# Four heads' subtraction on GpSimd, a folded normalisation, a re-ordered attention step and a grouped last combine in a four-layer gated block

## The chip, the cores and the metric

The kernel runs on one core of one Trainium2 chip. The metric is the device time of one execution in microseconds (us). Three runs of the kernel before took 1787.92, 1788.48 and 1791.66 us.

The core's engines each work off their own queue in order: TensorE (PE, with its weight loads as PEld), VectorE (DVE), ScalarE (ACT), GpSimd (POOL) and SyncE (SP, which issues DMAs). They wait for each other by semaphores alone.

## The reference, cut to what matters

x is 64 x 64 tokens of width 128, the context has the same shape. Four layers, each with a cross attention and a feed-forward part, both added through a gate:

```python
x = x + tanh(g_xattn[0]) * L0_xattn(layernorm(x), ctx, ctx, mask, ...)      # 16 heads of 8
x = x + tanh(g_ffn[0])   * L0_ffn(layernorm(x), ...)                        # 16 experts, top 1
x = x + tanh(g_xattn[1]) * L1_xattn(layernorm(x), ctx, ctx, side, side, ..) # 16 heads of 8
x = x + tanh(g_ffn[1])   * L1_ffn(layernorm(x), ...)                        # ternary weights
x = x + tanh(g_xattn[2]) * L2_xattn(layernorm(x), ctx, ...)                 # one head
x = x + tanh(g_ffn[2])   * L2_ffn(layernorm(x), ...)                        # 8 experts, top 2
x = x + tanh(g_xattn[3]) * L3_xattn(layernorm(x), ctx, ...)                 # linear attention
x = x + tanh(g_ffn[3])   * L3_ffn(layernorm(x), ...)                        # 8 experts, top 2
```

A 16-head attention is `softmax(q k^T / sqrt(8) + bias) v` per head, where the bias is the mask (layer 0) or twice a side bias per head plus one of 64 x 64 (layer 1). The feed-forward part of layer 1 is

```python
h = gelu(x @ ternary(W_fc).T)
h = (h - mean(h)) * rsqrt(var(h) + eps) * ln_w + ln_b
y = h @ ternary(W_proj).T
```

## The kernel before, in words

All 4096 tokens stay in SBUF as 32 tiles of 128 tokens (`core.x`), and the context stays there transposed (`ctxT`). The layers follow each other in phases with a barrier of all engines between them: l0a (16-head attention and router), l0e, l0c (experts and their combination), l1a (16-head attention), l1f (ternary feed-forward), l2a (attention and router), l2e, l2c, l3a, l3e, l3c, and a last phase that stores x. Inside a phase each engine runs its own loop over steps, written by hand: the order of the calls in that loop is the order of its queue, and a call for tile i+2 works two tiles ahead.

**The 16-head attentions** (`attention16`). A tile holds two batches of 64 tokens. POOL's `spread` multiplies the transposed keys `kT` with the pattern `own`, which gives `kbd`, keys for four heads side by side (L311); its `side_add` (l1a only, L320) adds the common bias to the side bias that a DMA brought; its `shifted` adds a constant row to x (L327). PE's `scores` writes 64 queries x 2 by 16 x 64 keys as 128 x 1024 into PSUM (`ps_s`, L386). DVE's `masked` adds the mask or the side bias in place in PSUM (L542 or L546), `maximum` takes 16 maxima `mx` (L553), `centred` subtracts them and writes `s2` to SBUF (L561). ACT's `exponent` makes `p` (L489). PE transposes it in two halves (`turn_p`, L401), ACT copies each (L497), PE multiplies with the values (L413), DVE normalises (L570, L573), PE turns and projects the output (L421, L427), DVE adds it to x (L581). In one step, ACT runs `exponent(i+1)`, `outputs(i)`, `turned_x(i+4)`, `turned(i+1)`, `projected(i+4, i+2)` (which writes `qT` and `kT` of tile i+4, L474 and L476, and the values of i+2), `normalised(i+5)`; POOL runs `side_add(i+3)`, `spread(i+4)`, `shifted(i+4)`, and in l0a the router's prefix, statistics and scatter, once for four tiles. `ps_s` is single: the next tile's scores wait until `centred` has read it.

**The ternary feed-forward part** (`ternary_ffn`). For each tile PE turns x and makes 512 hidden values, ACT applies gelu, DVE takes statistics, POOL takes the root, DVE normalises (`inner`), PE turns the 512 columns and multiplies with `w_out`, and adds the constant row `shift` by a product of one row with ones (L1500). DVE adds the gated result to x.

**Attention of layer 2** (`attention1`). A step holds four tiles (8 steps). The router for the same tiles is woven in: statistics, `normalise`, `turn`, `turned`, `logits`, `read`, `choose`, `prefix`, `positions` (L965, L967), `slots`, then indirect DMAs by POOL.

**The last combine** (`combine`, L1293) fetches two expert rows for each token, in groups of eight tiles; DVE adds both, weighted, to x (L1346, L1354) and takes statistics of x (L1359). Then `store_x` (L617) stores all of x in one DMA.

## Time and profile before

| | us |
|---|---|
| runs | 1787.92, 1788.48, 1791.66 |
| profiled execution, device time | 1785.92 |
| its span | 1784.1 |
| l0a | 28 to 290 |
| l1a | 390 to 572 |
| l1f | 572 to 700 |
| l2a | 700 to 886 |
| l3c and store | 1742 to 1784 |

The span runs from the first to the last instruction in the trace, and the device time has 1.8 us around it. PE is busy for 70% of the span, DVE for 57%, ACT for 38%, POOL for 43%. All these are means over stages that are bound by different things, so each stage has to be read by itself: a step of the stage is looked at in the timeline, and the wait that ends last in it is what bounds it. Of TensorE the profile gives the granted clock: 1.00 is 2.4 GHz and 0.50 is 1.2 GHz. A row of the timeline is the start, the duration, the engine, the line, the operation with output and inputs, shapes, and, in brackets, for how long the engine had been idle before and what released it. The profile leaves the numbers out of the names of tiles (`s2` stands as `s`).

### The profile page before, as it was taken

Reading aid. Unit: us, or ns where it says so; the run is one execution under the profiler, and the core shown is the slowest. Engines: PE = TensorE matmul, PEld = TensorE weight load, DVE = VectorE, ACT = ScalarE, POOL = GpSimd, SP = SyncE. Lnnn points to the kernel's source line nnn. Section 1 sums busy time; section 2 is a strip of 40 time slices with the busy share of each in tenths; the row PEclk is TensorE's granted clock in tenths of the full one; section 3 lists DMA queues with packets and bytes.
Section 4 is the critical chain, followed back from the end, with each engine's and each line's share of the span. In section 5 each row is a group of like instructions: output and inputs, shape, how many; then the busy total and the mean of one; then the engine's idle time right before and its main releaser. Section 6 shows DMA issues by size and latency. Waiting matters only on the chain. (4 is left out here: it accounts for less than half of the span.)

```text
span 1784.1 us, 36467 instructions
## 1 busy us (share of the span) xinstructions
PE 1254.2 (70%) x11820; PEld 999.8 (56%) x11820; DVE 1009.0 (57%) x3037; ACT 675.4 (38%) x1574; POOL 769.6 (43%) x1000
## 2 busy tenths in 40 slices
PE   3888864918886997545189980178888854999980
PEld 2766653916664564334177870156666643888860
DVE  3877751258887666554422226768888841444435
ACT  2765531317885343323033330035455421222220
POOL 1345544517773113534434440045777762333330
PEclk9998876958998899765599995599999976999995
DMA  4322103633331002000176753100000002222205
GB/s 125 110 88 84 57 14 104 185 108 103 108 108 37 1 0 61 16 25 33 65 195 197 200 146 97 37 1 2 14 17 18 17 27 77 74 63 75 60 26 141
DMA packets 155861, 129.96 MB, mean 73 GB/s; under 512 B 21162, under 2 KB 133564, under 8 KB 155712
## 3 DMA queue, kind: packets, MB, share of 16 engines
q1 hardware_dynamic: 144448, 106.98, 21.1%
q0 software_dynamic: 11264, 21.07, 3.5%
q8 instruction: 85, 1.39, 0.3%
q14 instruction: 64, 0.52, 0.1%
HBM read 89.77 MB, written 40.57 MB: 73 GB/s over the span
## 5 line engine op out<-in xcount | busy, mean ns | idle before, releaser
L1284 POOL DMA_INDIRECT l_rows_out<-l3e_y,l3e_target x80 | 77.7, 971 | 176.1 <-DVE l3e_y L1271 164.0
L1238 ACT ACTIVATE l3e_sT<-l3e_ps_h 128x256 f32<-128x256 f32 x160 | 61.3, 383 | 178.2 <-PE l3e_ps_h L1208 150.8
L1284 POOL DMA_INDIRECT l_rows_out<-l2e_y,l2e_target x80 | 77.7, 971 | 115.9 <-DVE l2e_y L1269 95.6
L1257 DVE TENSOR_TENSOR l3e_hT<-l3e_sT,l3e_ps_h 128x256 f32<-128x256 f32 x160 | 67.3, 421 | 99.0 <-ACT l3e_sT L1238 97.4
L1235 ACT ACTIVATE l2e_hT<-l2e_ps_h,l2e_b 128x256 f32<-128x256 f32 x160 | 66.0, 473 | 110.7 <-PE l2e_ps_h L1203 103.1
L1207 PE MATMUL l3e_ps_h<-l3e_xT,l3e_w 128*128 128x256 f32 x320 | 100.8, 397 | 4.9 <-DVE l3e_xT L1248 0.6
L1000 POOL DMA_INDIRECT l_rows_in<-l2a_rt_rows,l2f_slot x64 | 62.6, 978 | 81.7 <-ACT l2a_rt_rows L855 64.3
L1208 PE MATMUL l3e_ps_h<-l3e_xT,l3e_w 128*128 128x256 f32 x320 | 96.1, 382 | 0.0
L1217 PE MATMUL l2e_ps_y<-l2e_w,l2e_hT 128*128 128x128 f32 x640 | 79.5, 277 | 0.1
L1203 PE MATMUL l2e_ps_h<-l2e_xT,l2e_w 128*128 128x256 f32 x320 | 77.7, 386 | 0.7 <-DVE l2e_xT L1248 0.6
L1217 PE MATMUL l3e_ps_y<-l3e_w,l3e_hT 128*128 128x128 f32 x640 | 78.0, 275 | 0.0
L1217 PEld LDWEIGHTS l2e_ps_y<-l2e_w,l2e_hT 128*128 128x128 f32 x640 | 75.4, 193 | 0.7 <-issue 0.5
L320 POOL TENSOR_TENSOR l1a_side<-l1a_side,l1a_neg 128x1024 f32<-128x1024 f32 x32 | 75.7, 2364 | 0.0
L1217 PEld LDWEIGHTS l3e_ps_y<-l3e_w,l3e_hT 128*128 128x128 f32 x640 | 74.7, 192 | 0.1
L311 POOL TENSOR_TENSOR l0a_kbd<-l0a_kT,l0a_own 128x512 f32<-128x512 f32 x32 | 33.2, 1037 | 93.1 <-ACT l0a_kT L476 93.0
L1000 POOL DMA_INDIRECT l_rows_in<-l3a_rt_rows,l3f_slot x64 | 64.5, 1008 | 19.2 <-issue 14.0
L1207 PEld LDWEIGHTS l3e_ps_h<-l3e_xT,l3e_w 128*128 128x128 f32 x320 | 53.6, 192 | 27.2 <-DVE l3e_hT L1257 20.1
L1208 PEld LDWEIGHTS l3e_ps_h<-l3e_xT,l3e_w 128*128 128x128 f32 x320 | 61.5, 192 | 8.6
L1203 PEld LDWEIGHTS l2e_ps_h<-l2e_xT,l2e_w 128*128 128x128 f32 x320 | 58.8, 194 | 7.8 <-issue 1.0
L1457 POOL TENSOR_TENSOR l1f_rs<-l1f_ve,l1f_half 128x1 f32<-128x1 f32 x32 | 17.6, 550 | 103.9 <-DVE l1f_ve L1578 103.9
L2013 PE MATMUL l3a_ps_ym<-l3a_wout,l3a_lob 128*128 128x128 f32 x8 | 2.0, 438 | 84.2 <-DVE l3a_wout L2256 84.2
L1248 DVE COPY l2e_xT<-l2e_ps_x 128x256 f32<-128x256 f32 x40 | 17.0, 424 | 77.5 <-PE l2e_ps_x L1193 56.3
(528 smaller groups left out, 3737.6 us busy)
## 6 DMA issues: line engine op xcount, KB each, us to landing
l2e_w<-in_L_ffn_w SPq DMA_DIRECT2D x80, 256.0 KB
l1a_side<-in_fside_Bx16xSxS SPq DMA_DIRECT2D x32, 512.0 KB, 3.6
l0e_w<-in_L_ffn_w SPq DMA_DIRECT2D x32, 256.0 KB
l_rows_in<-l0a_fill_rows SPq DMA_DIRECT2D x14, 528.0 KB, 2.7
l_rows_out<-l0a_fill_rows SPq DMA_DIRECT2D x12, 512.0 KB
l3e_w<-in_L_ffn_W SPq DMA_DIRECT2D x24, 256.0 KB
l2e_rows<-l_rows_in SPq DMA_DIRECT2D x40, 132.0 KB
l3e_rows<-l_rows_in SPq DMA_DIRECT2D x40, 132.0 KB
```

What stands on the lines that cost most here:

```text
L311: pool.tensor_tensor(kbd[:, t % 2, :, :, :], kT[:, :, :].unsqueeze(2).broadcast_to([P, 2, HG, S]), own[:, :].unsqueeze(1).unsqueeze(3).bro ...
L320: pool.tensor_tensor(buf, buf, neg[:, t, :].unsqueeze(1).broadcast_to([P, H16, S]), ALU.add).then_inc(s["side_ready"], 1)
L1000: pool.indirect_dma_start(out=r.rows_in, out_offset=bass.IndirectOffsetOnAxis(ap=r.slot[:, k, t:t + 1], axis=0), in_=self.rows[:, t, k, :] ...
L1203: nc.tensor.matmul(ps_h[f][:, 0:CHUNK], w1[:, k, f * P:(f + 1) * P], xT[:, b, :], start=True, stop=True).then_inc(h_ps, 1)
L1207: nc.tensor.matmul(ps_h[f % 2][:, 0:CHUNK], w1[:, k, f * P:(f + 1) * P], xT[:, b, :], start=True, stop=True)
L1208: nc.tensor.matmul(ps_h[2 + f % 2][:, 0:CHUNK], w3[:, k, f * P:(f + 1) * P], xT[:, b, :], start=True, stop=True).then_inc(h_ps, 1)
L1217: last = nc.tensor.matmul(ps_y[a][:, 0:D], hT[:, b, f, a * P:(a + 1) * P], w2[:, k, f, :], start=(f == 0), stop=(f == FC - 1))
L1235: nc.scalar.activation(hT[:, b, f, :], ps_h[f][:, 0:CHUNK], act_func, **bias).then_inc(h_ready, 1)
L1238: nc.scalar.activation(sT[:, f % 2, :], ps_h[f % 2][:, 0:CHUNK], act_func).then_inc(s_ready, 1)
L1257: nc.vector.tensor_tensor(hT[:, b, f, :], sT[:, f % 2, :], ps_h[2 + f % 2][:, 0:CHUNK], ALU.mult).then_inc(h_ready, 1)
L1284: pool.indirect_dma_start(out=r.rows_out, out_offset=bass.IndirectOffsetOnAxis(ap=target[:, c % 2, a:a + 1], axis=0), in_=y[:, c % 2, a, : ...
L1457: pool.tensor_tensor(rs[:, k, :], ve[:, k, :], half[:, :], ALU.pow).then_inc(s["rs_ready"], 1)
```

## The change

In both 16-head attentions the masked scores go to a new SBUF tile `s1` (in `order` and profile they read as `s`, like `s2`), so that the next tile's scores wait for `masked` alone. DVE's `centred` subtracts the maxima for twelve heads; a new POOL operation `centred_group` does it for the other four (128 x 256). `exponent` waits for both. `masked` of the next tile waits for both readers of `s1`.

In the ternary part the normalisation goes into the weights: `w_out` is scaled by the gate and has its column means subtracted, the gelu's values are transposed as they are, and the result is scaled by the root when it is added to x. The constant row is added by POOL (`shifted`) and the product of one row is gone. The loop that was rolled is written out.

In layer 2's attention the router's calls stand elsewhere in the step, and the relu of the context is ACT's. The last combine and the store become one phase, `combine_and_store`, with three engines and groups of four tiles, without statistics.

```diff
--- before.py
+++ after.py
...
+            def centred_group(t):
+                if not is_tile(t):
...
+                pool.wait_ge(s["max_ready"], t + 1)
+                reused(pool, s["p_ready"], t)
+                n = H16 - HG
+                pool.tensor_tensor(s2[:, n:H16, :], s1[:, G - 1, :].rearrange("p (h k) -> p h k", k=S),
+                                   mx[:, n:H16].unsqueeze(2).broadcast_to([P, HG, S]), ALU.subtract).then_inc(s["s2_pool"], 1)
...
             for i in range(-5, LAST):
                 side_add(i + 3)
                 spread(i + 4)
                 shifted(i + 4)
+                centred_group(i + 2)
...
-                reused(pe, s["s2_ready"], t)
+                reused(pe, s["masked"], t)
...
+                act.wait_ge(s["s2_pool"], t + 1)
                 reused(act, s["pT_ps"], 2 * t)
...
                 if not is_tile(t):
                     return
                 dve.wait_ge(s["s_ps"], t + 1)
+                reused(dve, s["s2_ready"], t)
+                reused(dve, s["s2_pool"], t)
                 if side is None:
-                    at = scored.rearrange("p g (h k) -> p g h k", k=S)
-                    V.tensor_tensor(at, at, neg[:, t, :].unsqueeze(1).unsqueeze(1).broadcast_to([P, G, HG, S]), ALU.add
-                                    ).then_inc(s["masked"], 1)
+                    V.tensor_tensor(s1[:, :, :].rearrange("p g (h k) -> p g h k", k=S), scored.rearrange("p g (h k) -> p g h k", k=S),
+                                    neg[:, t, :].unsqueeze(1).unsqueeze(1).broadcast_to([P, G, HG, S]), ALU.add).then_inc(s["masked"], 1)
                 else:
                     dve.wait_ge(s["side_ready"], t + 1)
-                    V.scalar_tensor_tensor(out=scored, in0=side_buf[:, t % SIDE, :, :], scalar=2.0, in1=scored,
+                    V.scalar_tensor_tensor(out=s1[:, :, :], in0=side_buf[:, t % SIDE, :, :], scalar=2.0, in1=scored,
                                            op0=ALU.mult, op1=ALU.add).then_inc(s["masked"], 1)
 
             def maximum(t):
...
-                                mx[:, :].rearrange("p (g h) -> p g h", g=G).unsqueeze(3).broadcast_to([P, G, HG, S]), ALU.subtract
-                                ).then_inc(s["s2_ready"], 1)
+                n = H16 - HG
+                V.tensor_tensor(s2[:, 0:n, :], s1[:, 0:G - 1, :].rearrange("p g (h k) -> p (g h) k", k=S),
+                                mx[:, 0:n].unsqueeze(2).broadcast_to([P, n, S]), ALU.subtract).then_inc(s["s2_ready"], 1)
...
+            for g in range(NG):
+                at = slice(g * GROUP, (g + 1) * GROUP)
+                for k in (1, 0):
+                    sp.dma_start(got[:, k, at, :], tiles[k, :, at, :]).then_inc(rows_arrived[g], 16)
+            x_tiles = flat(out).rearrange("(n p) d -> p n d", p=P)
+            for g in range(NG):
+                at = slice(g * GROUP, (g + 1) * GROUP)
+                sp.wait_ge(x_ready, (g + 1) * GROUP)
+                sp.dma_start(x_tiles[:, at, :], core.x[:, at, :]).then_inc(stored, 16)
...
+            for t in range(NT):
+                if t % GROUP == 0:
+                    act.wait_ge(rows_arrived[t // GROUP], 32)
+                nc.scalar.activation(part[:, t, :], got[:, 1, t, :], ACT.Copy, scale=r.weight[:, 1, t:t + 1]).then_inc(scaled, 1)
...
+        def _(pool):
+            for t in range(NT):
+                pool.wait_ge(scaled, t + 1)
+                pool.tensor_tensor(core.x[:, t, :], core.x[:, t, :], part[:, t, :], ALU.add).then_inc(added, 1)
...
+        def _(dve):
+            for t in range(NT):
+                if t % GROUP == 0:
+                    dve.wait_ge(rows_arrived[t // GROUP], 32)
+                dve.wait_ge(added, t + 1)
+                nc.vector.scalar_tensor_tensor(out=core.x[:, t, :], in0=got[:, 0, t, :], scalar=r.weight[:, 0, t:t + 1], in1=core.x[:, t, :],
+                                               op0=ALU.mult, op1=ALU.add).then_inc(x_ready, 1)
...
                 pool.wait_ge(s["ve_ready"], t + 1)
-                reused(pool, s["hn_ready"], t - 1)
+                reused(pool, s["x_ready"], t - 1)
...
+                pool.wait_ge(s["shift_ready"], 1)
+                pool.wait_ge(s["xn_ready"], t + 1)
+                pool.tensor_tensor(core.x[:, t, :], core.x[:, t, :], shift[:, :], ALU.add).then_inc(s["x_shifted"], 1)
...
+            for f in range(FC):
+                last = nc.tensor.matmul(ps_y[1][:, 0:D], ones[:, :], w_out[:, f, :], start=(f == 0), stop=(f == FC - 1))
+            last.then_inc(s["col_ps"], 1)
...
             def turn_h(t, k):
-                pe.wait_ge(s["hn_ready"], t + 1)
+                pe.wait_ge(s["h_ready"], t + 1)
...
-                    nc.tensor.matmul(ps_y[k][:, :], hT[:, k, f * P:(f + 1) * P], w_out[:, f, :], start=(f == 0), stop=False)
-                nc.tensor.matmul(ps_y[k][:, :], core.ones[:, :], shift[:, :], start=False, stop=True).then_inc(s["y_ps"], 1)
-
-            def step(t, k):
+                    last = nc.tensor.matmul(ps_y[k][:, :], hT[:, k, f * P:(f + 1) * P], w_out[:, f, :], start=(f == 0), stop=(f == FC - 1))
+                last.then_inc(s["y_ps"], 1)
+
+            for t in range(-3, NT + 1):
+                k = t % 2
                 turn_x(t + 2, k)
                 turn_h(t, k)
                 hidden(t + 2, k)
                 project(t, k)
-            steps(pe, step)
...
+            dve.wait_ge(s["quantised"], 3)
+            V.tensor_scalar(w_out[:, :, :], w_out[:, :, :], core.gates[:, gate:gate + 1], None, ALU.mult).then_inc(s["gated"], 1)
             dve.wait_ge(s["shift_ps"], 1)
-            V.tensor_copy(shift[:, :], ps_y[0][0:1, 0:D]).then_inc(s["shift_ready"], 1)
+            V.tensor_scalar(shift[:, :], ps_y[0][:, 0:D], core.gates[:, gate:gate + 1], None, ALU.mult).then_inc(s["shift_ready"], 1)
+            dve.wait_ge(s["col_ps"], 1)
+            dve.wait_ge(s["gated"], 1)
+            V.scalar_tensor_tensor(out=w_out[:, :, :], in0=ps_y[1][:, 0:D].unsqueeze(1).broadcast_to([P, FC, D]), scalar=-1.0 / F, in1=w_out[:, :, :],
+                                   op0=ALU.mult, op1=ALU.add).then_inc(s["folded"], 1)
...
+                reused(dve, s["rs_ready"], t - 1)
                 V.tensor_scalar(ve[:, k, :], mv[:, k, 1:2], LN_EPS, None, ALU.add).then_inc(s["ve_ready"], 1)
-
-            @for_tile
-            def inner(t, k):
-                dve.wait_ge(s["rs_ready"], t + 1)
-                reused(dve, s["hT_ps"], t - 1)
-                V.tensor_scalar(hn[:, k, :], h[:, k, :], mv[:, k, 0:1], rs[:, k, :], ALU.subtract, ALU.mult).then_inc(s["hn_ready"], 1)
...
             def residual(t, k):
                 dve.wait_ge(s["y_ps"], t + 1)
-                V.scalar_tensor_tensor(out=core.x[:, t, :], in0=ps_y[k][:, :], scalar=core.gates[:, gate:gate + 1],
+                dve.wait_ge(s["rs_ready"], t + 1)
+                dve.wait_ge(s["x_shifted"], t + 1)
+                V.scalar_tensor_tensor(out=core.x[:, t, :], in0=ps_y[k][:, :], scalar=rs[:, k, :],
                                        in1=core.x[:, t, :], op0=ALU.mult, op1=ALU.add).then_inc(s["x_ready"], 1)
...
-            def step(t, k):
-                inner(t + 1, 1 - k)
-                normalise(t + 3, 1 - k)
-                residual(t - 1, 1 - k)
-                variance(t + 2, k)
-            steps(dve, step)
+            for t in range(-3, NT + 1):
+                normalise(t + 3, (t + 1) % 2)
+                residual(t - 1, (t - 1) % 2)
+                variance(t + 2, t % 2)
...
             for i in range(-3, NSTEP + 2):
                 scores(i + 1)
-                router.turn(pe, i - 1, ps_r)
                 project_context(i + 3)
+                router.positions(pe, i - 2, ps_l[:, 256:512])
                 turn_p(i)
                 turn_x(i + 2)
-                router.logits(pe, i - 1, ps_l)
                 values(i)
                 project(i + 2)
-                router.positions(pe, i - 1, ps_l[:, 256:512])
+                router.logits(pe, i - 1, ps_l)
+                router.turn(pe, i, ps_r)
...
+            def context(c):
...
+                act.wait_ge(s["c_ps"], c + 1)
+                reused(act, s["s_ps"], c - 1)
+                nc.scalar.activation(yp[:, c % 2, :], ps_c[:, :], ACT.Relu, bias=b[:, :]).then_inc(s["yp_ready"], 1)
...
             for i in range(-3, NSTEP + 2):
-                router.turned(act, i - 1, ps_r)
                 turned(i)
                 turned_x(i + 2)
                 exponent(i + 1)
                 projected(i + 2)
+                context(i + 3)
                 router.normalise(act, i)
+                router.turned(act, i, ps_r)
...
             for i in range(-3, NSTEP + 2):
                 softmax(i + 1)
-                context(i + 3)
                 if i == -2:
                     masks()
+                router.slots(dve, i - 2, ps_l[:, 256:512])
+                residual(i)
+                router.statistics(dve, i, s["summed"])
                 router.read(dve, i - 1, ps_l)
-                residual(i)
                 router.choose(dve, i - 1)
                 router.prefix(dve, i - 1)
-                router.statistics(dve, i, s["summed"])
-                router.slots(dve, i - 1, ps_l[:, 256:512])
...
-        combine(nc, core, "l3c", r)
+        combine_and_store(nc, core, "l3c", r, out)
```

On POOL, in the middle of l1a, two steps of before (`side` is the side bias, `kbd` the spread keys):

```order
L320 TENSOR_TENSOR l1a_side<-l1a_side,l1a_neg 128x1024
L311 TENSOR_TENSOR l1a_kbd<-l1a_kT,l1a_own 128x512
L327 TENSOR_TENSOR x<-x,l1a_shift 128x128
L320 TENSOR_TENSOR l1a_side<-l1a_side,l1a_neg 128x1024
L311 TENSOR_TENSOR l1a_kbd<-l1a_kT,l1a_own 128x512
L327 TENSOR_TENSOR x<-x,l1a_shift 128x128
```

and of after, where `centred_group` (L336) stands at the end of the step:

```order
L321 TENSOR_TENSOR l1a_side<-l1a_side,l1a_neg 128x1024
L312 TENSOR_TENSOR l1a_kbd<-l1a_kT,l1a_own 128x512
L328 TENSOR_TENSOR x<-x,l1a_shift 128x128
L336 TENSOR_TENSOR l1a_s<-l1a_s,l1a_mx 128x256
L321 TENSOR_TENSOR l1a_side<-l1a_side,l1a_neg 128x1024
L312 TENSOR_TENSOR l1a_kbd<-l1a_kT,l1a_own 128x512
```

The subtraction for tile i+2 stands behind the spreading of the keys of tile i+4.

On PE, a step in the middle of l2a before (`ps_s` scores, `ps_r` the router's turned rows, `ps_c` and `ps_p` projections, `ps_t` turned probabilities, `ps_l` logits and positions, `ps_o` output):

```order
L1702 MATMUL l2a_ps_s<-l2a_yp,l2a_xp 128x128 x4
L871 MATMUL l2a_ps_r<-ident,l2a_rt_rows 128x128 x4
L1676 MATMUL l2a_ps_c<-ctxT,l2a_wT 128x512
L1711 MATMUL l2a_ps_t<-ident,l2a_p 128x128 x4
L1684 MATMUL l2a_ps_x<-ident,l2a_xn 128x128 x4
L890 MATMUL l2a_ps_l<-l2a_rt_wg,l2a_rt_xT 128x8 x4
L1722 MATMUL l2a_ps_o<-l2a_cx,l2a_pT 128x128 x4
L1692 MATMUL l2a_ps_p<-l2a_xnT,l2a_wT 128x512
L965 MATMUL l2a_ps_l<-l2a_rt_member,l2a_rt_before 128x32
L967 MATMUL l2a_ps_l<-l2a_rt_running,l2a_rt_ones 128x32
```

and after:

```order
L1756 MATMUL l2a_ps_s<-l2a_yp,l2a_xp 128x128 x4
L1730 MATMUL l2a_ps_c<-ctxT,l2a_wT 128x512
L1017 MATMUL l2a_ps_l<-l2a_rt_member,l2a_rt_before 128x32
L1019 MATMUL l2a_ps_l<-l2a_rt_running,l2a_rt_ones 128x32
L1765 MATMUL l2a_ps_t<-ident,l2a_p 128x128 x4
L1738 MATMUL l2a_ps_x<-ident,l2a_xn 128x128 x4
L1776 MATMUL l2a_ps_o<-l2a_cx,l2a_pT 128x128 x4
L1746 MATMUL l2a_ps_p<-l2a_xnT,l2a_wT 128x512
L942 MATMUL l2a_ps_l<-l2a_rt_wg,l2a_rt_xT 128x8 x4
L923 MATMUL l2a_ps_r<-ident,l2a_rt_rows 128x128 x4
```

The positions product moved from the end of the step that made its input to the start of the next, and the turn of the router's rows from the start of the next step to the end of the same one.

## Rows read from the trace of the kernel before

**Rows 1.** Windows by stage: start:end, length, busy time (count) by engine, PEclk, DMA share, GB/s.

```profile
390.00:572.00 182.00, 145.57 (x2306) 114.85 (x2306) 152.41 (x256) 132.99 (x322) 121.35 (x101) 0.93 0.33 99
700.00:886.00 186.00, 83.36 (x354) 62.49 (x353) 94.69 (x430) 48.16 (x129) 94.00 (x111) 0.63 0.14 43
1742.00:1784.00 42.00, 0.00 (x0) 0.00 (x0) 23.08 (x96) 0.00 (x0) 0.00 (x0) 0.50 0.57 150
```

**Rows 2.** Timeline of l1a, one step: start, duration, engine, line, operation.

```profile
468.96 1.04 ACT L489 ACTIVATE l1a_p<-l1a_s 128x1024 f32<-128x1024 f32 x1
...
471.76 1.22 DVE L561 TENSOR_TENSOR l1a_s<-l1a_ps_s,l1a_mx 128x1024 f32<-128x1024 f32 x1
...
473.16 1.04 POOL L311 TENSOR_TENSOR l1a_kbd<-l1a_kT,l1a_own 128x512 f32<-128x512 f32 x1 [1.21 <-ACT l1a_kT L476]
...
474.16 0.46 POOL L327 TENSOR_TENSOR x<-x,l1a_shift 128x128 f32<-128x128 f32 x1
...
474.57 2.37 POOL L320 TENSOR_TENSOR l1a_side<-l1a_side,l1a_neg 128x1024 f32<-128x1024 f32 x1
```

**Rows 3.** Timeline, DVE: first and last masking add of l1a and of l0a.

```profile
403.89 1.23 DVE L546 SCALAR_TENSOR_TENSOR l1a_ps_s<-l1a_side,l1a_ps_s 128x1024 f32<-128x1024 f32 x1 [4.34 <-POOL l1a_side L320]
...
558.65 1.23 DVE L546 SCALAR_TENSOR_TENSOR l1a_ps_s<-l1a_side,l1a_ps_s 128x1024 f32<-128x1024 f32 x1 [0.23 <-PE l1a_ps_s L386]
...
43.16 1.23 DVE L542 TENSOR_TENSOR l0a_ps_s<-l0a_ps_s,l0a_neg 128x1024 f32<-128x1024 f32 x1 [1.55 <-PE l0a_ps_s L386]
...
246.78 1.22 DVE L542 TENSOR_TENSOR l0a_ps_s<-l0a_ps_s,l0a_neg 128x1024 f32<-128x1024 f32 x1
```

**Rows 4.** Timeline of l0a, POOL, PE and ACT around one router block.

```profile
156.80 1.11 POOL L954 TENSOR_TENSOR l0a_rt_running<-l0a_rt_running,l0a_rt_picks 128x16 f32<-128x16 f32 x4 [0.67 <-DVE l0a_rt_picks L924]
...
157.27 0.33 PE L421 MATMUL l0a_ps_b<-ident,l0a_o 128*128 128x128 f32 x1 [1.34 <-DVE l0a_o L573]
...
164.66 1.05 POOL L311 TENSOR_TENSOR l0a_kbd<-l0a_kT,l0a_own 128x512 f32<-128x512 f32 x1
...
165.79 0.71 PE L401 MATMUL l0a_ps_t<-ident,l0a_p 128*128 128x128 f32 x4 [2.24 <-DVE l0a_rt_spot L977]
...
171.61 1.06 ACT L489 ACTIVATE l0a_p<-l0a_s 128x1024 f32<-128x1024 f32 x1
...
177.57 1.03 POOL L311 TENSOR_TENSOR l0a_kbd<-l0a_kT,l0a_own 128x512 f32<-128x512 f32 x1 [5.79 <-ACT l0a_kT L476]
```

**Rows 5.** Windows in l0a around the same block, columns as in rows 1.

```profile
157.00:162.00 5.00, 4.61 (x75) 3.92 (x75) 4.61 (x8) 3.59 (x10) 3.92 (x15) 1.00 0.37 108
168.00:173.00 5.00, 5.00 (x60) 3.55 (x59) 1.26 (x3) 3.25 (x9) 2.45 (x3) 0.50 0.06 19
178.00:183.00 5.00, 4.22 (x53) 3.29 (x54) 3.53 (x8) 3.00 (x6) 2.03 (x3) 1.00 0.11 34
```

**Rows 6.** Timeline of l0a, then line L920: count, ns min/median/max.

```profile
99.65 1.04 POOL L311 TENSOR_TENSOR l0a_kbd<-l0a_kT,l0a_own 128x512 f32<-128x512 f32 x1 [4.32 <-ACT l0a_kT L476]
...
99.96 0.81 DVE L920 TENSOR_TENSOR l0a_rt_eq<-l0a_rt_lg,l0a_rt_best 128x64 f32<-128x64 f32 x1
...
L920 DVE TENSOR_TENSOR l0a_rt_eq<-l0a_rt_lg,l0a_rt_best x8: 224/864/927, 100.0 to 274.7; 128x64 f32<-128x64 f32 x8
```

**Rows 7.** Timeline of PE in l1f, then line L1567, with its first and last start.

```profile
606.38 0.48 PE L1500 MATMUL l1f_ps_y<-l1f_shift,ones 1*128 1x128 f32 x2
...
L1567 DVE TENSOR_SCALAR l1f_xn<-x,mean,rstd x32: 325/341/343, 583.8 to 686.2; 128x128 f32 x24, 128x128 f32<-128x128 f32 x8
```

**Rows 8.** Timeline of l2a: two residuals, seven steps apart, and a positions product.

```profile
719.23 0.87 DVE L1825 SCALAR_TENSOR_TENSOR x<-l2a_ps_o,l2a_rgate,x 128x128 f32<-128x128 f32 x3 [0.84 <-PE l2a_ps_o L1722]
...
757.89 0.60 PE L965 MATMUL l2a_ps_l<-l2a_rt_member,l2a_rt_before 128*128 128x32 f32 x2 [8.44 <-issue]
...
846.55 0.61 DVE L1825 SCALAR_TENSOR_TENSOR x<-l2a_ps_o,l2a_rgate,x 128x128 f32<-128x128 f32 x2 [1.45 <-issue]
```

**Rows 9.** Chain of waits at the end: start, duration, what.

```profile
1744.76 6.07 DMA l3c_got<-l_rows_out
```

More of the change, by code:

```diff
@@ L1528, in turned_h @@
                 nc.scalar.copy(hT[:, k, :], ps_t[k][:, :]).then_inc(s["hT_ready"], 1)
-            def step(t, k):
+            nc.scalar.preload_act_table(ACT.Gelu)
+            for t in range(-3, NT + 1):
+                k = t % 2
                 turned_x(t + 2, k)
@@ L1533, in step @@
                 hidden(t + 2, k)
-            nc.scalar.preload_act_table(ACT.Gelu)
-            steps(act, step)
         @block.vector
```

72 lines of the change are left out of this document (36 added, 36 removed).

## The prediction

> **What bounds the kernel now.** I read the windows by stage first, then inside each touched stage the timeline of one step, and asked which wait ends last there. In the second 16-head attention (l1a) DVE is busy 152.41 of 182.00 us [rows 1]: no engine waits long, and a tile goes round masked → maximum → centred → scores. The masking adds of tiles 0 and 31 start at 403.89 and 558.65 [rows 3], so a step takes 154.76/31 = 4.99 us. In the first (l0a) they start at 43.16 and 246.78 [rows 3]: 203.62/31 = 6.57, because the router's work comes on top every fourth tile. In l2a no engine is busy for more than 94.69 of 186.00 us and the granted clock is 0.63 [rows 1]: that stage is a chain of waits. The ternary layer l1f is bound by PE. The last stage is a DMA and then DVE alone, 23.08 us [rows 1, 9].
>
> The profiled execution took 1785.92 us (span 1784.1 and 1.82 around it); the median of the three runs is 1788.48, 0.14% more. The sum is made against 1785.92.
>
> **Part 1: the subtraction that is shared with GpSimd.** It takes a quarter of 1.22 us [rows 2] from DVE, about 0.3 per tile, and by writing the masked scores to SBUF it lets the next tile's score products start a maximum and a subtraction earlier. Both shorten the loop that bounds a step now. What it adds is a longer loop. POOL's queue is in order, and `centred_group(i+2)` stands behind `spread(i+4)` and `shifted(i+4)`; `spread(i+4)` waits for `kT(i+4)`, which ACT writes after the exponentials of tile i+1, the two pT copies and qT. The exponentials of tile i+2 now wait for the group. So each exponential waits for the one before it by way of transposes, projections, ACT and POOL. In the step shown the exponentials start at 468.96 and spread starts at 473.16, 4.20 later, after POOL had waited 1.21 for kT; shift starts at 474.16 and the next work at 474.57 [rows 2]. Before, what stood behind that was `side_add`, which nobody needed at once. Now it is the group: 4.20 + 1.00 + 0.41 and the group itself.
>
> The trace has no POOL subtraction of 128x256. Its bounds are 0.46 (128x128) and 1.04 (128x512); the side add of 128x1024 takes 2.37 [rows 2], a quarter of it is 0.6, and I take 0.65. The step is then 6.26, with the semaphore 6.3 (bounds 6.1 to 6.7), instead of 4.99: +1.3 for 31 steps, **+41** (+34 to +52). Nothing covers it: PE's transposes, pT, the value product and the output of the tile all follow the exponentials, and each engine has its whole step's work behind them.
>
> Then the clock. PE now waits about 1.8 us in a row for the exponentials of each step. A wait of 2.24 at 165.79 [rows 4] was followed by 0.50 (the lower of the two levels, 1.2 GHz) from 168 to 173; after one of 1.34 at 157.27 [rows 4] the clock stayed at 1.00 [rows 5]. 1.8 lies between them. At the low clock the exponentials start at 171.61 and spread at 177.57 [rows 4], 5.96 later instead of 4.20, so a low step takes about 8.0. I take one step in five low, 6.65 on average: **+51** in l1a. None low is +41, all of them +95.
>
> In l0a the same loop gives 31 × 6.3 = 195. About six times the router's POOL work stands between the group and the next spread: it began at 156.80 and spread followed at 164.66, 7.86 later [rows 4]; with spread, shift and group behind it such a step is about 10.2, 4 more than a plain one: +24. Together 219 against 203.6, +16 at full clock. Each of these long steps leaves PE idle for longer than 2.24; one or two low steps behind each, 1.8 us dearer, add 11 to 21. Taken **+30** (+15 to +50).
>
> **A rule against the change.** DVE's `centred` now has both inputs in SBUF. The trace shows what that can cost beside POOL: the router's comparison of 128x64 with two SBUF inputs took 0.81 at 99.96, while POOL's spread ran from 99.65 for 1.04; over eight times its minimum is 224 ns and its median 864 [rows 6]. The Trainium skill, "SBUF — State Buffer", section "SBUF: two separate sides", says that DVE and GpSimd share a port pair as an exclusive lock: a DVE operation with two SBUF inputs and a GpSimd operation that reads SBUF do not share, the second waits for the whole of the first. The trace agrees with it (864 beside 224 ns). In the steps as I lay them out it costs nothing: masking starts when the group ends, so `centred` starts about 2.7 after the exponentials, when the side add (2.37) is over and spread (4.20) has not begun. By the rule it would cost if the two drift together; that is the rival below.
>
> **Part 2: l1f.** Folding the inner normalisation into the weights removes the shift product per tile, 0.48 us of PE [rows 7], and one DVE pass over 128x512; PE binds (32 tiles from 583.8 to 686.2 by the DVE line [rows 7], 3.30 each). 32 × 0.48 = 15.4. The setup gets eight passes of column sums, by the same row 0.24 each, 1.9, and two DVE passes of which part lies beside PE: −2.2 in all. The added POOL operation (0.46 per tile, [rows 2]) lies beside 3 us of PE. **−13** (−8 to −17; the upper end if the removed pass also shortens waits).
>
> **Part 3: l2a.** From the first residual (719.23) to the one seven steps on (846.55) [rows 8] is 127.3, 18.2 per step. In it PE waits up to 8.44 in front of the positions product, for the router's prefix of the same quad [rows 8]; the change moves that product a step later, and the relu of the context from DVE to ACT. Floor is DVE's busy time, 94.69/8 = 11.8 per step [rows 1]. But `scores` and the softmax now stand behind the router's `turn`, which waits for the residual of the same step and ACT's normalisation, and PE stays idle for more than half of the stage (busy 83.36 of 186.00 [rows 1]), so the clock stays at 0.50 for much of it. I take 16: 7 × 2.2 = **−15** (−45 at the floor, +5 if the new chain is as long as the old).
>
> **Part 4: the end.** Before: the first rows land 6.07 after 1744.76, and DVE then works 23.08 until the store of all of x is issued [rows 1, 9]. After: no statistics of x, three engines, and stores by groups. 32 POOL adds of 0.46 [rows 2] are 14.7 if DVE's adds run beside them, some 23 if they alternate; then a last small store in place of a whole one. −16 to −8, taken **−10**.
>
> **Sum.** +51 +30 −13 −15 −10 = +43: 1785.9 + 43 = 1829, and with some of the 2.6 to the median 1830. Slower by 2.4%.
>
> **Rivals.**
> A, the lock on top: `centred` or the router's operations meet POOL in each step. Price by rows 6: 0.864 − 0.224 = 0.64 per meeting, 62 steps, +40: about 1870. For it: DVE and POOL both become later in l0a. Against: the 1.8 us gap of POOL ahead of spread, in which `centred` fits.
> B, the low clock throughout: +95 in l1a and +50 in l0a instead of +51 and +30: about 1894. Against: a low step has little idle PE, and the clock comes back (1.00 again from 178 to 183 [rows 5]).
> C, faster: the l2a chain collapses to DVE's floor, 11.8 a step, −45, while the clock stays at 1.00 in the attentions (+34 and +16), and parts 2 and 4 give −13 and −10: 1786 + 50 − 68 = 1768. It decides from an l2a step of about 14.4 downwards at those attention prices (7 × 3.8 = 27 meets the rest of +27). For it: the moved product is the largest wait of l2a. Against: the granted clock there, 0.63 [rows 1].
> D, the change doesn't do what it says: the group is early enough and the loop stays at 5 per tile. Then −38 and up, about 1748. It would need kT(i+4) to be there before the exponentials of i+1 are; POOL waited 1.21 for it in the step shown [rows 2].
>
> **How the numbers follow.** My forecast (the chain, with few low steps) 0.79, A 0.06, B 0.06, C 0.05, D 0.02, and 0.02 that gains and losses cancel. Low end of the forecast: attentions at full clock +41 and +16, −13, l2a at −25, −10: 1795. High end: +70 and +42 (every second step low), −10, l2a −15, −10: 1863. Range 1795 to 1865, with A and B mostly outside. Within 0.2% (about 3.6 us, as much as measurements of this kernel can tell from no change) 0.03; faster 0.07; slower 0.90.
>
> **What would show it.** In l1a masking adds 6.3 to 6.7 apart, the exponentials' idle time ended by POOL's subtraction, POOL waiting nearly 2 us for kT in each step, DVE busy for less than 0.8 of the stage. In l1f a mean distance of 2.8. In l2a residuals 14 to 17 apart. At the end the last store issued some 10 us earlier after the landing. It is wrong if l1a steps stay near 5 (the group does not wait for kT), or if the fall of l2a outweighs both attentions.

## The result and the profile after

The changed kernel takes 1852.71 us (median of 10 runs, 1848.01 to 1860.52), the kernel before 1786.2 (10 runs) beside it. The ratio is 1.0376, 95% interval 1.0344 to 1.0408: slower by 3.8%. The prediction was 1830, range 1795 to 1865, slower. The profiled execution took 1857.24, its span is 1855.1; against the profiled execution before (1785.92) that is +71.3.

From a stage's first to its last instruction in the two traces: l0a 258.3 → 307.0 (+48.7), l1a 179.8 → 258.8 (+79.0), l1f 125.8 → 101.1 (−24.7), l2a 182.1 → 163.7 (−18.4), from the end of l3e to the end of the span 48.5 → 32.9 (−15.6). Together +69.0; the stages that the change does not touch, with the barriers between them, are some 2 longer.

The windows by stage after answer to [rows 1] (start:end, length, busy time of PE, PEld, DVE, ACT and POOL with counts, granted clock, DMA share, GB/s); the first is l0a, the second l1a, then l1f, l2a and the end:

```profile
28.00:345.00 317.00, 211.50 (x2435) 170.59 (x2435) 166.85 (x337) 141.05 (x331) 149.69 (x289) 0.76 0.19 59
438.00:698.00 260.00, 193.30 (x2306) 158.09 (x2306) 146.18 (x251) 135.87 (x321) 140.92 (x133) 0.72 0.23 68
698.00:800.00 102.00, 85.99 (x498) 63.57 (x498) 69.39 (x225) 47.38 (x97) 31.38 (x66) 0.91 0.02 6
800.00:966.00 166.00, 78.49 (x354) 60.41 (x354) 94.51 (x437) 54.06 (x138) 94.28 (x114) 0.66 0.16 48
1822.00:1855.00 33.00, 0.00 (x0) 0.00 (x0) 14.32 (x32) 10.21 (x32) 14.77 (x33) 0.51 0.70 191
```

In l1a DVE does 6 us less than in [rows 1] and the stage is 79 longer; the granted clock fell from 0.93 to 0.72. One step of it, answering to [rows 2] (timeline; in brackets the idle time ahead and what ended it):

```profile
528.78 1.06 ACT L501 ACTIVATE l1a_p<-l1a_s 128x1024 f32<-128x1024 f32 x1 [1.22 <-issue]
...
529.89 1.11 PE L412 MATMUL l1a_ps_t<-ident,l1a_p 128*128 128x128 f32 x4 [1.84 <-ACT l1a_p L501]
...
534.50 0.36 ACT L487 ACTIVATE l1a_kT<-l1a_ps_a,l1a_bias 128x128 f32<-128x128 f32 x1
...
534.93 1.04 POOL L312 TENSOR_TENSOR l1a_kbd<-l1a_kT,l1a_own 128x512 f32<-128x512 f32 x1 [3.92 <-ACT l1a_kT L487]
...
535.93 0.45 POOL L328 TENSOR_TENSOR x<-x,l1a_shift 128x128 f32<-128x128 f32 x1
...
536.34 0.61 POOL L336 TENSOR_TENSOR l1a_s<-l1a_s,l1a_mx 128x256 f32<-128x256 f32 x1
...
537.04 1.06 ACT L501 ACTIVATE l1a_p<-l1a_s 128x1024 f32<-128x1024 f32 x1 [1.22 <-issue]
```

The loop can be read line by line: exponentials, TensorE that had waited 1.84 for them, kT, GpSimd that had waited 3.92 for kT, spread, shift, group, and 0.1 later the next exponentials, 8.26 after the last. In 30 of the 32 tiles the exponentials start 0.08 to 0.09 after the group's end and at least 1.97 after DVE's part of the subtraction, so the group is what they wait for (the profile itself puts the end of this wait down to "issue"). Here TensorE's four turns took 1.11; in the steps of 6.31 they took 0.66, so this one ran at the low clock. First and last masking adds, answering to [rows 3], and what GpSimd waited for over the stages (total us, times, longest):

```profile
453.67 1.22 DVE L559 SCALAR_TENSOR_TENSOR l1a_s<-l1a_side,l1a_ps_s 128x1024 f32<-128x1024 f32 x1 [4.53 <-POOL l1a_side L321]
...
686.52 1.22 DVE L559 SCALAR_TENSOR_TENSOR l1a_s<-l1a_side,l1a_ps_s 128x1024 f32<-128x1024 f32 x1 [0.56 <-PE l1a_ps_s L397]
...
42.09 1.23 DVE L555 TENSOR_TENSOR l0a_s<-l0a_ps_s,l0a_neg 128x1024 f32<-128x1024 f32 x1 [1.55 <-PE l0a_ps_s L397]
...
290.05 1.21 DVE L555 TENSOR_TENSOR l0a_s<-l0a_ps_s,l0a_neg 128x1024 f32<-128x1024 f32 x1
```

```profile
POOL l0a_kbd L312 <- ACT l0a_kT L487: 119.6, 27, 7.5
POOL l1a_kbd L312 <- ACT l1a_kT L487: 103.4, 30, 10.3
```

l1a: 232.85/31 = 7.51 per step (4.99 before); l0a: 247.96/31 = 8.00 (6.57 before). Of the 31 distances between masking adds in l1a eight are 6.31 or 6.32, one is 6.49, and 22 lie from 7.26 to 8.26. Over those eight the granted clock is 1.00, over the 22 it is 0.50 to 0.78. The two subtractions themselves (source view: ns minimum/median/maximum, first and last start):

```profile
L575 DVE TENSOR_TENSOR l1a_s<-l1a_s,l1a_mx x32: 946/948/1905, 456.2 to 689.2; 128x768 f32<-128x768 f32 x32
...
L336 POOL TENSOR_TENSOR l1a_s<-l1a_s,l1a_mx x32: 607/612/616, 459.3 to 689.1; 128x256 f32<-128x256 f32 x32
```

Nearly all take what their size asks (0.95 for 12 heads; 0.61, forecast 0.65). Of DVE's 32 only three took clearly longer (1.13, 1.33 and 1.91): the two hardly ever meet here. For l1f, the normalising line answers to the second of [rows 7], the two residuals to [rows 8], and the last lines of the timeline of the end stand for [rows 9]:

```profile
L1626 DVE TENSOR_SCALAR l1f_xn<-x,mean,rstd x32: 336/338/340, 714.1 to 790.1; 128x128 f32<-128x128 f32 x32
```

```profile
827.20 1.13 DVE L1879 SCALAR_TENSOR_TENSOR x<-l2a_ps_o,l2a_rgate,x 128x128 f32<-128x128 f32 x4 [1.51 <-PE l2a_ps_o L1776]
...
932.13 1.13 DVE L1879 SCALAR_TENSOR_TENSOR x<-l2a_ps_o,l2a_rgate,x 128x128 f32<-128x128 f32 x4 [7.80 <-remote]
...
1845.48 6.32 DVE L670 SCALAR_TENSOR_TENSOR x<-l3c_got,l3f_weight,x 128x128 f32<-128x128 f32 x14
...
1845.83 5.56 POOL L662 TENSOR_TENSOR x<-x,l3c_part 128x128 f32<-128x128 f32 x12
```

l1f goes at (790.1 − 714.1)/31 = 2.45 per tile (3.30 before), l2a at 104.93/7 = 15.0 per step (18.2 before), and at the end DVE's and GpSimd's adds run side by side at 0.45 to 0.46 per tile.

### The profile page after: what moved, and what is told of

Read it like the earlier page. It is cut to its first block and busy times, and to the rows that moved or that the text cites. A ratio compares the mean times of both kernels' runs of the same rounds, so it can differ in the third digit from the quotient of the medians.

```text
span 1855.1 us, 36329 instructions
## 1 busy us (share of the span) xinstructions
PE 1295.5 (70%) x11764; PEld 1050.6 (57%) x11764; DVE 972.8 (52%) x2935; ACT 695.5 (37%) x1614; POOL 839.5 (45%) x1128
## 5 line engine op out<-in xcount | busy, mean ns | idle before, releaser
L412 PE MATMUL l0a_ps_t<-ident,l0a_p 128*128 128x128 f32 x256 | 56.4, 362 | 57.2 <-ACT l0a_p L501 51.3
L412 PE MATMUL l1a_ps_t<-ident,l1a_p 128*128 128x128 f32 x256 | 61.1, 386 | 49.1 <-ACT l1a_p L501 49.1
L312 POOL TENSOR_TENSOR l1a_kbd<-l1a_kT,l1a_own 128x512 f32<-128x512 f32 x32 | 34.0, 1061 | 103.4 <-ACT l1a_kT L487 103.4
L412 PEld LDWEIGHTS l0a_ps_t<-ident,l0a_p 128*128 128x128 f32 x256 | 40.3, 187 | 66.8 <-ACT l0a_p L501 59.3
L412 PEld LDWEIGHTS l1a_ps_t<-ident,l1a_p 128*128 128x128 f32 x256 | 44.6, 200 | 57.1 <-ACT l1a_p L501 56.9
L1259 PEld LDWEIGHTS l3e_ps_h<-l3e_xT,l3e_w 128*128 128x128 f32 x320 | 53.7, 192 | 27.0 <-DVE l3e_hT L1309 20.0
```

Source lines behind the costliest of these rows:

```text
L312: pool.tensor_tensor(kbd[:, t % 2, :, :, :], kT[:, :, :].unsqueeze(2).broadcast_to([P, 2, HG, S]), own[:, :].unsqueeze(1).unsqueeze(3).bro ...
L412: last = nc.tensor.transpose(ps_t[:, j, :], p[:, 2 * j:2 * j + 2, :].rearrange("q a k -> q (a k)"), core.ident[:, :])
L1259: nc.tensor.matmul(ps_h[f % 2][:, 0:CHUNK], w1[:, k, f * P:(f + 1) * P], xT[:, b, :], start=True, stop=True)
```

## The experiments

The chips differ a little (the kernel before had medians of 1786, 1772, 1782 and 1778 in the four sets of runs), so results are given as ratios to it on the same chip. The changed kernel stands at 1.0376.

**The group's place in GpSimd's queue.**

```diff
+                centred_group(i + 2)
                 spread(i + 4)
                 shifted(i + 4)
-                centred_group(i + 2)
```

> The changed kernel with one call moved: GpSimd's subtraction for tile i+2 stands ahead of the spreading of the keys of tile i+4 in its step instead of behind it, in both 16-head attentions. Theory (the loop exponentials - kT - spread - group - exponentials is what costs): the group no longer waits for kT, the step of l1a falls from 7.5 us back to about 5.0, l0a's from 8.0 to about 6.6 and the total from 1853 to about 1730. Rival 1 (the lock between DVE's and GpSimd's reads of SBUF): both subtractions now run at the same time, so DVE's rises from 0.95 by up to 0.6 or GpSimd's from 0.61, and l1a stays at 5.6 or more. Rival 2 (it is the single s1 or the reading of SBUF that costs, not the place in the queue): the total stays above 1830.

Measured: 1749.16, ratio 0.9885 (0.9838 to 0.9933). One moved line takes away 5% of the time. l1a went from 258.8 to 182.5 us, with steps of 4.98 to 5.03 after the first three; l0a from 307.0 to 281.4, less than expected, since there the router's work still stands ahead of the group of the following tile. The loop is shown. But rival 1 is in this trace too (source view, columns as above):

```profile
L575 DVE TENSOR_TENSOR l1a_s<-l1a_s,l1a_mx x32: 1005/1540/1890, 428.4 to 585.6; 128x768 f32<-128x768 f32 x32
...
L336 POOL TENSOR_TENSOR l1a_s<-l1a_s,l1a_mx x32: 613/1328/1337, 429.4 to 585.5; 128x256 f32<-128x256 f32 x32
```

Now that they meet, DVE's subtraction takes 1.54 instead of 0.95 and GpSimd's 1.33 instead of 0.61. The steps stayed at 5.0 all the same: DVE was not what bound them (the last experiments show it). That both are slow where they meet costs DVE 0.6 per tile, twice what the group was to save.

**No group at all, and the old attention.** The first leaves `s1` in SBUF and has DVE subtract for all sixteen heads, the second takes the whole attention of before and leaves the other three parts changed.

```diff
-                centred_group(i + 2)
...
-                act.wait_ge(s["s2_pool"], t + 1)
...
-                n = H16 - HG
-                V.tensor_tensor(s2[:, 0:n, :], s1[:, 0:G - 1, :]...
+                n = H16
+                V.tensor_tensor(s2[:, 0:n, :], s1[:, 0:G, :]...
```

> The changed kernel without the GpSimd subtraction: DVE subtracts all sixteen heads, still from the masked scores in SBUF; the other four changes stay. Theory: l1a at 5.0 us per tile or a little under (DVE has 152 of 182 us there, 0.3 more per tile than with the group), l0a as before, total about 1725 to 1735, so that the group by itself costs 120. Rival (the masked scores in SBUF cost, or single s1): above 1790.

> The changed kernel with the 16-head attention of before; the ternary part, the order in layer 2's attention and the last combine are the changed ones. Theory (the parts add up, since a barrier parts the stages): 1786 - 25 - 16 - 16 = 1729, from the distances of stages in the two traces. Rival (gains in later stages come from the changed attention's timing, such as the state of the clock at a stage's start): off by more than 6 from that. Against the run without the group it prices the masked scores in SBUF alone: equal within 4 by the theory that the DVE's three passes bound l1a in both.

Measured: without the group 1715.11, ratio 0.9673 (0.9634 to 0.9712); old attention 1715.71, ratio 0.9704 (0.9645 to 0.9763), which is 1733 on the profiled 1785.92. The stages of the first section give 1785.9 − 24.7 − 18.4 − 15.6 = 1727, which lies within the interval of some 10 us to either side: the parts add up as far as this can tell. The two runs are the same within their intervals, and l1a goes at 4.99 per tile in the middle of both. So the group in this place costs 1.0376 − 0.9673 = 7% of the kernel before, some 125 us, and the masked scores in SBUF bring nothing that can be told (l1a as a whole is even 5 us longer with them in these two traces, 184.8 against 179.7). That last point speaks against what the prediction took to bound l1a. ScalarE's queue in the run without the group shows what does:

```profile
503.91 1.04 ACT L499 ACTIVATE l1a_p<-l1a_s 128x1024 f32<-128x1024 f32 x1
...
505.69 1.25 ACT L507 COPY l1a_pT<-l1a_ps_t 128x512 f32<-128x512 f32 x2 [0.29 <-PE l1a_ps_t L411]
507.40 0.37 ACT L484 ACTIVATE l1a_qT<-l1a_ps_a,l1a_bias 128x128 f32<-128x128 f32 x1 [0.46 <-PE l1a_ps_a L382]
507.67 0.36 ACT L486 ACTIVATE l1a_kT<-l1a_ps_a,l1a_bias 128x128 f32<-128x128 f32 x1
...
508.50 0.49 ACT L469 ACTIVATE l1a_xn<-x,nmr,rstd 128x128 f32<-128x128 f32 x1
508.90 1.04 ACT L499 ACTIVATE l1a_p<-l1a_s 128x1024 f32<-128x1024 f32 x1
```

From exponentials to exponentials (4.99) ScalarE waits twice, 0.29 and 0.46, both times for TensorE, which itself waits for the exponentials; and the next exponentials start without a wait for DVE. Read so, it is a ring of ScalarE and TensorE; the last experiment tests it. The kernel before has the same two waits in its step:

```profile
485.70 1.25 ACT L497 COPY l1a_pT<-l1a_ps_t 128x512 f32<-128x512 f32 x2 [0.29 <-PE l1a_ps_t L401]
487.41 0.37 ACT L474 ACTIVATE l1a_qT<-l1a_ps_a,l1a_bias 128x128 f32<-128x128 f32 x1 [0.46 <-PE l1a_ps_a L372]
...
488.90 1.04 ACT L489 ACTIVATE l1a_p<-l1a_s 128x1024 f32<-128x1024 f32 x1
```

**The clock.** Eight turns of the identity fill TensorE's wait in l1a.

```diff
+                if routing is None and half == 0 and t > 0:
+                    pe.wait_ge(s["pT_ready"], 2 * t - 1)
+                    for j in range(8):
+                        nc.tensor.transpose(ps_t[:, j % 4, :], core.ident[:, :], core.ident[:, :])
                 pe.wait_ge(s["p_ready"], t + 1)
```

> The changed kernel with eight more turns of the identity on TensorE in each step of l1a, just ahead of the wait for the exponentials, into the tile that is written next anyway: they fill 1.2 of the 1.8 us that TensorE waits there and change nothing else. Theory (the steps of 7.6 to 8.3 us are steps at the low clock, which follow from that wait): the granted clock in l1a rises from about 0.7 to near 1.00, all steps come to 6.3, l1a loses 31 x 1.2 = 37 us and the total is about 1815. Rival (the long steps come from POOL, the DMA of the side bias or from ACT): steps stay spread from 6.3 to 8.3 and the total stays within 5 of 1853, or rises by what the turns cost at the low clock.

Measured: 1815.84, ratio 1.0239 (1.0197 to 1.0281). More work on TensorE, and by the two ratios 1.3% less time. The first and last masking adds of l1a, and its window:

```profile
452.57 1.22 DVE L563 SCALAR_TENSOR_TENSOR l1a_s<-l1a_side,l1a_ps_s 128x1024 f32<-128x1024 f32 x1 [4.54 <-POOL l1a_side L321]
...
648.59 1.22 DVE L563 SCALAR_TENSOR_TENSOR l1a_s<-l1a_side,l1a_ps_s 128x1024 f32<-128x1024 f32 x1
```

```profile
438.00:660.00 222.00, 173.20 (x2554) 142.32 (x2554) 143.89 (x246) 135.42 (x321) 140.56 (x132) 0.94 0.26 80
```

196.02/31 = 6.32 per step, all but the first three and the last of them 6.32; the granted clock is 0.94 in place of 0.72, and l1a takes 222.3 in place of 258.8: 36.5 of the 79 us that l1a lost are the clock's, the other 42.5 are the loop itself. l0a, which has no filler, stayed at 308.1.

**What l1f gained from.** First the loop written out, then the constant row on GpSimd as well, both on the kernel before.

```diff
-            for t in range(-3, 4):
-                step(t, t % 2)
-            with eng.Fori(2, NT // 2 - 2) as u:
-                step(u * 2, 0)
-                step(u * 2 + 1, 1)
-            for t in range(NT - 4, NT + 1):
+            for t in range(-3, NT + 1):
                 step(t, t % 2)
```

> The kernel before with one edit: the loop over tiles of the ternary part written out instead of rolled. It asks why l1f lost 25 us in the changed kernel where the removed product is worth 15. Theory A (the rolled loop's own instructions on each queue cost part of the 3.30 us per tile): l1f falls from 126 by about 5 to 10 us. Theory B (it is the shift product and the folded pass): l1f stays within 2 us of 126.

```diff
-                nc.tensor.matmul(ps_y[k][:, :], core.ones[:, :], shift[:, :], start=False, stop=True)
...
+            def shifted(t, k):
+                pool.tensor_tensor(core.x[:, t, :], core.x[:, t, :], shift[:, :], ALU.add)
```

> The kernel before with the written-out loop and the constant row added to x by GpSimd in place of the product of one row; the inner normalisation stays a DVE pass. If PE binds l1f as the prediction has it, this step gives the 0.48 us per tile of the removed product, 15 us below the written-out loop, and the folding, which takes work from DVE alone, gives the rest up to the 25 of the changed kernel: little. If instead the pass of DVE was on the chain of a tile, this gives less than 10 and the folding more.

Measured: ratios 0.9998 (0.997 to 1.0027) and 0.9998 (0.9969 to 1.0028), neither to be told from no change. In their traces l1f takes 120.2 and 123.6 us (125.8 before, 101.1 in the changed kernel). A whole kernel is good to a few us for such a difference (l0a, the same code in all three traces, took 258.3, 251.1 and 263.1). l1f itself varies less, 101.1 to 102.6 in the ten traces with the changed code, so the first step is probably worth some 5, and the second takes 3 of them back. Why removing 0.48 us of TensorE per tile brings nothing, the second's timeline tells:

```profile
642.64 0.34 DVE L1592 SCALAR_TENSOR_TENSOR x<-l1f_ps_y,gates,x 128x128 f32<-128x128 f32 x1
...
644.45 0.55 POOL L1452 TENSOR_TENSOR l1f_rs<-l1f_ve,l1f_half 128x1 f32<-128x1 f32 x1 [2.27 <-DVE l1f_ve L1580]
...
645.04 0.67 DVE L1586 TENSOR_SCALAR l1f_hn<-l1f_h,l1f_mv,l1f_rs 128x512 f32<-128x512 f32 x1 [0.67 <-POOL l1f_rs L1452]
...
645.88 0.34 DVE L1592 SCALAR_TENSOR_TENSOR x<-l1f_ps_y,gates,x 128x128 f32<-128x128 f32 x1
```

DVE waits 0.67 for GpSimd's root, normalises, does the rest of its step, and GpSimd waits 2.27 for the next variance: a ring of DVE and GpSimd, 3.24 per tile. With the loop alone the same ring takes 3.12, and the difference is in the normalising pass, first with the loop alone, then with GpSimd's row as well (source view):

```profile
L1579 DVE TENSOR_SCALAR l1f_hn<-l1f_h,l1f_mv,l1f_rs x32: 545/546/549, 584.2 to 680.3; 128x512 f32<-128x512 f32 x32
```

```profile
L1586 DVE TENSOR_SCALAR l1f_hn<-l1f_h,l1f_mv,l1f_rs x32: 666/668/678, 595.9 to 697.0; 128x512 f32<-128x512 f32 x32
```

It grows by 0.12 where GpSimd's row addition runs beside it. The folding takes this pass out of the ring. But TensorE was hardly less of a bound. With the loop alone it is busy for 89.26 of 90 us in the middle of l1f (columns as in the windows above):

```profile
590.00:680.00 90.00, 89.26 (x495) 62.80 (x494) 65.97 (x202) 41.98 (x87) 15.72 (x30) 1.00 0.00 1
```

With the product gone it is 75.47 of 90 and waits for DVE. So neither relief alone could bring much, and only both together give the 2.45 of the changed kernel; the folding alone was not run, so its part is inferred.

**What bounds l1a at 4.99.** A first order, on the run without the group, moved all projections ahead; ScalarE's copies move in the same way (not shown).

```diff
                 scores(i + 2)
-                turn_x(i + 4)
+                project(i + 4, i + 2)
                 turn_o(i)
                 turn_p(i + 1, 0)
                 output(i)
                 turn_p(i + 1, 1)
-                project(i + 4, i + 2)
+                turn_x(i + 5)
                 values(i + 1)
```

> The run without the group, with another order in both 16-head attentions: TensorE projects tile i+4 ahead of turning the probabilities, ScalarE copies q, k and v ahead of the probabilities, and x is turned a step earlier. It asks what bounds l1a at 4.99 us per tile. Theory (not DVE's round of masked, maximum, centred and scores, as the prediction had it, but ScalarE's queue: exponentials, two waits of 0.29 and 0.46 for TensorE, its copies, the next exponentials): without those two waits DVE's work of about 4.65 per tile binds, l1a falls to 4.65 to 4.8 per tile, 6 to 10 us for the stage, the total to about 1700. Rival (DVE's round binds, as the prediction said): l1a stays at 4.99.

> The same new order, and in l1a alone GpSimd's subtraction for four heads, placed ahead of the spreading of keys. Theory: now that DVE binds, the quarter pass that GpSimd takes (0.3 per tile) shows: l1a at 4.4 to 4.6 per tile, the total 5 to 10 below the run with the new order alone. Rival (the lock, with both subtractions at one time, or POOL's own work of 4.5 per tile with its waits): no better than the new order alone, or worse.

Measured: 1757.36, ratio 0.9871 (0.9818 to 0.9923), and 1760.26, 0.9866 (0.9822 to 0.9911): slower than without the new order, l1a at 5.78 and 5.80 per tile. ScalarE in the first of them:

```profile
531.54 0.27 ACT L514 COPY l1a_oT<-l1a_ps_b 128x128 f32<-128x128 f32 x1 [1.68 <-PE l1a_ps_b L431]
...
538.06 0.27 ACT L514 COPY l1a_oT<-l1a_ps_b 128x128 f32<-128x128 f32 x1 [2.44 <-PE l1a_ps_b L431]
```

The order was a bad one: ScalarE now waits 1.68 in most steps, and up to 2.69, for the turned outputs behind the projections, and copies pT late in its step, for which TensorE's value products wait another 0.37 in the step shown. Both expectations missed, and the bound stays open here, except that taking a quarter of a pass from DVE changed nothing. A narrower edit, again on the run without the group, says more: the value projection alone moves, into the time in which TensorE waits for the exponentials, and ScalarE's waits follow it.

```diff
             def turn_x(t):
...
+                if is_tile(tv):
+                    for b in range(2):
+                        for h in range(2):
+                            last = nc.tensor.matmul(ps_v[...], core.ctxT[...], w[:, 2, :], start=True, stop=True)
             def project(t, tv):
...
-                if is_tile(tv):
-                    for b in range(2):
-                        for h in range(2):
-                            last = nc.tensor.matmul(ps_v[...], core.ctxT[...], w[:, 2, :], start=True, stop=True)
```

> The run without the group, with one piece of TensorE's work moved in both 16-head attentions: the value projection (0.66 us) stands right behind the turning of x, in the 0.5 us in which TensorE waits for the exponentials, instead of behind the q and k projections, whose end ScalarE then need not wait 0.46 for. Theory (ScalarE's queue with its two waits for TensorE bounds l1a at 4.99): the wait of 0.46 goes, l1a falls to 4.65 to 4.8 per tile, where DVE's work of 4.65 binds: 6 to 10 us less in l1a, some in l0a, the total 10 to 15 below the run without the group. Rival (DVE's round of masked, maximum, centred and scores binds, as the prediction said): l1a stays at 4.99.

> The same, and in l1a alone GpSimd subtracts for four heads, ahead of the spreading of keys. Theory: with ScalarE's wait gone DVE binds, and the quarter pass that GpSimd takes off it (0.3 per tile) shows: l1a at 4.45 to 4.65, 5 to 9 us below the same without the group. Rival: GpSimd's own 4.5 per tile and the waits for the maxima bind, l1a no better or worse than without the group; or the two subtractions, now at one time, lock each other out and take 0.6 more.

> The run without the group once more, beside the two above on the same chip: ratio to the kernel before of 0.965 to 0.972 as before.

Measured: 1696.43, ratio 0.9535 (0.951 to 0.9559), the fastest of all, 5% faster than the kernel before; with the group in l1a 1706.17, ratio 0.9601 (0.957 to 0.9633); without either 1711.97, ratio 0.9625 (0.9601 to 0.965). In the first the step is 4.74; ScalarE's queue:

```profile
501.94 1.04 ACT L499 ACTIVATE l1a_p<-l1a_s 128x1024 f32<-128x1024 f32 x1
503.43 0.27 ACT L514 COPY l1a_oT<-l1a_ps_b 128x128 f32<-128x128 f32 x1 [0.45 <-PE l1a_ps_b L431]
...
504.71 0.59 ACT L507 COPY l1a_pT<-l1a_ps_t 128x512 f32<-128x512 f32 x1 [0.26 <-PE l1a_ps_t L411]
505.19 0.37 ACT L483 ACTIVATE l1a_qT<-l1a_ps_a,l1a_bias 128x128 f32<-128x128 f32 x1
...
506.69 1.04 ACT L499 ACTIVATE l1a_p<-l1a_s 128x1024 f32<-128x1024 f32 x1
```

The wait for q is gone, and a part of it has come back as a wait of 0.45 for the turned outputs. DVE's instructions are the same as in the run without the group; a product moved on TensorE took 4.99 to 4.74, so the ring of ScalarE and TensorE was the bound at 4.99, not DVE's round. For the kernel before, which has the same two waits and the same 4.99, this is inferred: the edit was not tried on it. At 4.74 DVE is close behind (in this l1a busy for 153.31 of 174.00 us); which of the two binds there was not parted. With the group l1a goes at 5.02, worse. Its timeline shows why:

```profile
504.32 2.36 POOL L321 TENSOR_TENSOR l1a_side<-l1a_side,l1a_neg 128x1024 f32<-128x1024 f32 x1
...
505.87 1.63 DVE L578 TENSOR_TENSOR l1a_s<-l1a_s,l1a_mx 128x768 f32<-128x768 f32 x1
...
506.64 1.33 POOL L336 TENSOR_TENSOR l1a_s<-l1a_s,l1a_mx 128x256 f32<-128x256 f32 x1
...
508.05 1.06 ACT L503 ACTIVATE l1a_p<-l1a_s 128x1024 f32<-128x1024 f32 x1 [0.49 <-DVE l1a_s L578]
```

DVE's subtraction is issued at 505.87 while GpSimd's side add runs until 506.68. It ends at 507.50: 0.82 after that add, little less than its 0.95. The group, issued at 506.64, ends at 507.97, 0.47 after DVE and again little less than its 0.61. Both look as if each had waited for the other to finish, and the exponentials now wait 0.49 for DVE. The Trainium skill, "SBUF — State Buffer", section "SBUF: two separate sides", has this as an exclusive lock between a DVE operation with two SBUF inputs and a GpSimd operation that reads SBUF; these rows agree with it. Even without a group the early value projection brings one such meeting: spread then runs into DVE's subtraction and takes 1.33 instead of 1.04.

## Why the prediction was right, and where it was not

**The loop through GpSimd's queue** was the step on which the sign rested, and it holds in every piece: spread to shift 1.00, shift to group 0.41, group 0.61 (forecast 0.65), full-clock step 6.32 (forecast 6.3). With the filler l1a is 42.5 longer than before, where +41 was forecast at full clock. Moving the one call out of the loop took 7.5 back to 5.0, and without the group the kernel is 3.3% faster than before, not 3.8% slower.

**The share of low steps** is the term that was mis-sized. The price of a low step was right (8.0 forecast, 8.26 measured) and the wait that leads to it too (1.8 forecast, 1.84), but the prediction put it in one step of five, between a wait of 2.24 that had led to the low clock and one of 1.34 that had not; 22 of 31 steps were longer than 7.2. That made l1a +79 in place of +51: the clock took 36.5 by the filler's run, where 10 were allowed for it. l0a gave +48.7 in place of +30. Once the router's work has set in, its steps come in groups of four with two of more than 10.4 (9.24 and 10.33 in the first group), where the forecast had one of 10.2, and TensorE's wait in such a group is far longer than the 2.24 of [rows 4]:

```profile
166.55 1.11 PE L412 MATMUL l0a_ps_t<-ident,l0a_p 128*128 128x128 f32 x4 [5.91 <-ACT l0a_p L501]
```

The granted clock was 0.50 from 166 to 177. How much of l0a's excess is the clock and how much the longer wait was not parted. In both attentions together the result lies nearer to rival B (+95 and +50) than to the forecast (+51 and +30).

**The lock** was left out of the sum and that was right for this kernel (0.948 and 0.612 as a median): the delay that the loop makes keeps the two apart. Rival A's mechanism is seen in the kernels without that delay, with 0.6 to 0.7 per meeting, as its price by rows 6 had it, but with the group moved ahead it did not lengthen the step of l1a.

**What bounded l1a before** was named wrongly: not DVE's round of masked, maximum, centred and scores but, as far as the runs above reach, the ring of ScalarE and TensorE. No term hung on it, but the sentence that the change's two reliefs shorten the loop that binds fell with it: the masked scores in SBUF were worth nothing that the comparison of two runs can tell.

**l1f** gave 24.7 where 13 was forecast. The sum credited the removed product alone, with TensorE as the bound; the folded pass counted as hidden DVE work. TensorE was indeed busy nearly all the time, but the pass stood in a ring with GpSimd's root that was as long: the product removed alone was worth nothing. The loop written out gave some 5, for which the sum had no term, and the other 19 came with folding and product together.

**l2a** (−15, measured −18.4) was near. The steps came to 15.0 where 16 was taken, 22.4 less over seven of them, and the rest of the stage gave 4.0 back. One trace is a rough measure here: the stage took 157.1 to 165.8 in the ten traces with the new order and 182.1 to 184.3 in the three with the old. Which of the moved calls brought it was not tried. **The end** (−10, measured −15.6) was better than the value taken and at the good end of its bounds: the adds of DVE and GpSimd went side by side.

The misses had both signs: +28 and +19 in the attentions, −12, −3 and −6 in the other touched stages and +2 in the rest, +28 in all, hence 1857 in the profiled execution in place of 1829. That the total lies in the range is partly luck: without the 21 that the other stages gave beyond the forecast, the median would be near 1873, above the range's 1865. The sign and the loop are not luck.

## What to carry to other kernels

Before giving an idle engine a piece of a hot step, look at what stands ahead of it in that engine's queue: if that waits for something which the step's own result starts, the piece closes a loop whose length adds to every step, whatever the piece costs. (With the call one place earlier l1a was back at 5.0, though l0a, with the router's work in the same queue, was not back to its old length.) Then see whether the engine that is relieved binds at all; the busiest one (DVE, 152 of 182 us) did not, and a relief of it was worth nothing, while moving one product in a ring of two other engines took 5% off the step. And a wait of TensorE that grows, here from 0.51 to 1.84 us per step, may cost twice: once itself, once more through the clock.
